# A state-space layer with routed experts: choice by pair sums, gate weights made in the tiles, and another order of the work

### What is the reference?

```python
xB = einsum('bsd,nd->bsn', x, B)
state = tanh(state @ A.T + xb_t)                    # scan over the sequence
y = einsum('bsn,dn->bsd', states, C) + D * x + x
x2 = layernorm(x + layernorm(y) * gamma + beta)

scores = sigmoid(x2 @ router_weight.T)              # 8 experts in 2 groups of 4
choice = scores + correction_bias
group_scores = top_k(choice.reshape(-1, 2, 4), 2)[0].sum(-1)
group_idx = top_k(group_scores, 1)[1]
masked = where(score_mask > 0, choice, 0.0)         # the mask of the best group
topk_idx = top_k(masked, 2)[1]
topk_w = scores[topk_idx] / (scores[topk_idx].sum(-1) + 1e-20)
routed = sum over the two e of topk_w * (silu(x2 @ w_gate[e]) * (x2 @ w_up[e])) @ w_down[e]
shared = (silu(x2 @ sw_gate) * (x2 @ sw_up)) @ sw_down
out = layernorm(x2 + routed + shared)
```

### What does the change do?

The choice takes the largest of the twelve sums of two scores, in place of group masks, a top-8 and codes; `pick16` marks the pair whose sum is the greatest. The rows carry the tanh of the logits to the tiles, and the two gate weights are made there by VectorE; `weigh` on GpSimd is gone. A new step, `least_chosen`, tests once for all tokens that the lesser chosen score is positive. The residual additions move from VectorE to GpSimd, behind its constants. The scaling and splitting of the down weights moves into the first pass of the second scan, its high part from ScalarE to VectorE. In a tile iteration `t` comes ahead of `u`; the roots of a pair of tiles come ahead of the sends of the pair before. The last period and the first table are ordered anew, three small instructions join the table's first part, and the queue of loads has another order.

```diff
@@ plan @@
-            for i in range(NT + 8):
+            for i in range(NT + 5):
...
-                out = of("gp", 1) * (i % 2) + of("u", 1) + of("us", 1) + of("uh", 1) + of("v", 2) + of("ve", 2) + of("t", 0) + of("te", 0)
-                out += of("vl", 2) + of("d", 3) + of("dz", 3)
-                z, y = i - 3, i - 4
-                if 0 <= z < NT and ENDS[end_of[z]][-1] == z:
-                    out.append(("rr", end_of[z]))
-                if 0 <= y < NT and ENDS[end_of[y]][-1] == y:
-                    out += [("o", j) for j in ENDS[end_of[y]]] + [("os", j) for j in ENDS[end_of[y]]]
+                out = of("gp", 1) * (i % 2) + of("t", 0) + of("te", 0) + of("u", 1) + of("us", 1) + of("uh", 1)
+                out += of("v", 2) + of("ve", 2) + of("vl", 2) + of("d", 3) + of("dz", 3)
...
+                out += ended("rr", 3, False) + ended("o", 4, True) + ended("os", 5, True)
...
-        scan(T4)
+        scan(2)
+        put(("dm", 0), ("ds", 0), ("dc", 0), ("dl", 0))
+        scan(2)
         put(("A", 0), ("M", 0), ("r", 0), ("S", 0), ("b", 0), ("B", 0), ("R", 0))
         scan(T4)
-        put(("dm", 0), ("A", 1), ("ds", 0), ("X", 0, 0), ("X", 0, 1))
+        put(("A", 1), ("X", 0, 0), ("X", 0, 1))
...
+        def last_period(p):
...
+            put(("M", p), ("r", p), ("P", o))
+            for half in range(2):
+                put(("Y", g, half), ("T", g, half), ("K", g, half))
+            put(("E", o), *[("V", o, t) for t in range(T4)])
+            put(("S", p), ("U", n), ("s", n), ("L", g), ("Q", g), ("U", n + 1), ("s", n + 1))
+            put(("b", p), ("H", n), ("W", n), ("D", g), ("P", g), ("H", n + 1), ("W", n + 1), ("Z", n), ("E", g), ("Z", n + 1))
+            put(("V", g, 0), ("V", g, 1), ("B", p), ("R", p), ("V", g, 2), ("V", g, 3), ("X", p, 0), ("X", p, 1))
...
         g, n = G - 1, 2 * G - 2
-        put(("P", g - 1))
-        for half in range(2):
-            put(("Y", g, half), ("T", g, half), ("K", g, half))
-        put(("E", g - 1), *[("V", g - 1, t) for t in range(T4)])
+        put(*[("N", 0, part) for part in range(5)])
+        put(("Y", g, 0), ("T", g, 0), ("K", g, 0))
+        put(*[("N", 0, part) for part in range(5, PARTS)])
+        put(("Y", g, 1), ("T", g, 1), ("K", g, 1))
         put(("U", n), ("s", n), ("L", g), ("Q", g), ("U", n + 1), ("s", n + 1))
-        put(*[("N", 0, part) for part in range(PARTS)])
-        put(("H", n), ("H", n + 1), ("W", n), ("D", g), ("Z", n), ("W", n + 1), ("w", g))
-        amid = {0: [("P", g)], 1: [("E", g), *[("V", g, t) for t in range(T4)], ("Z", n + 1)]}
+        put(("H", n), ("W", n), ("H", n + 1), ("D", g), ("Z", n), ("W", n + 1), ("meet", 0))
+        amid = {0: [("P", g)], 1: [("E", g), ("Z", n + 1), *[("V", g, t) for t in range(T4)]]}
         amid.update({2 + part: [("N", 1, part)] for part in range(PARTS)})
+        amid[2 + PARTS] = [("least", 0)]
@@ loads, before and after the tiles @@
-            load_x(0)
-            load_x(1)
+            for n in range(4):
+                load_x(n)
...
-            sp.dma_start(C_sb[:, :, :], C.rearrange("(k p) n -> p k n", p=P)).then_inc(Cr_in, 16)
-            sp.dma_start(rw_sb[:, :], router_weight).then_inc(Cr_in, 16)
-            load_x(2)
-            load_x(3)
             load_weights(0)
             load_x(4)
             load_weights(1)
             load_x(5)
+            sp.dma_start(C_sb[:, :, :], C.rearrange("(k p) n -> p k n", p=P)).then_inc(Cr_in, 16)
+            sp.dma_start(rw_sb[:, :], router_weight).then_inc(Cr_in, 16)
+            load_x(6)
             sp.dma_start(D_bc[:, :], D.partition_broadcast(P)).then_inc(D_in, 16)
...
-            load_x(6)
             load_x(7)
...
+            sp.wait_ge(met_known, 1)
+            runs_met = sp.value_load(met[0:1, 0:1], min_val=0, max_val=1)
             for s in range(RING):
                 sp.wait_ge(out_sent[s], 16 * sum(1 for j in range(NT) if slot_of(j) == s))
-            sp.wait_ge(met_known, 1)
-            runs_met = sp.value_load(met[0:1, 0:1], min_val=0, max_val=1)
@@ VectorE @@
-            def residual(n):
-
-                dve.wait_ge(xT_turned, T4 * (n + 1))
-                tt(xres[:, n * T4:(n + 1) * T4, :], xres[:, n * T4:(n + 1) * T4, :],
-                   beta_bc[:, :].unsqueeze(1).to_broadcast([P, T4, DM]), ALU.add).then_inc(res_done, 1)
...
+            def by_pair(dst, of, T, op):
+
+                of = of.rearrange("p t (q a) -> p t q a", q=2)
+                dst = dst.rearrange("p t (q c) -> p t q c", q=2)
+                at = 0
+                for a in range(EPG - 1):
+                    n = EPG - 1 - a
+                    last = tt(dst[:, :, :, at:at + n], of[:, :, :, a:a + 1].to_broadcast([P, T, 2, n]), of[:, :, :, a + 1:EPG], op)
+                    at += n
+                return last
...
-                ranked(T4, th[:, tiles_, :], then)
-                for t in range(T4):
-                    then(nc.vector.max(top8[:, t, :], choice[:, t, :]), wait=(t == T4 - 1))
-                if g:
-                    dve.wait_ge(gates_ready, g)
-                then(tt(kept[:, :, :], choice[:, :, :], top8[:, :, 1:2].to_broadcast([P, T4, E]), ALU.is_ge))
-                then(tt(coded[:, :, :], kept[:, :, :], pow2[:, :].unsqueeze(1).to_broadcast([P, T4, E]), ALU.mult))
-                then(reduce(code[:, :], coded[:, :, :], AX_X, ALU.add))
-                tt(pick16[:, tiles_, :], code[:, :].unsqueeze(2).to_broadcast([P, T4, NC]),
-                   codes[:, :].unsqueeze(1).to_broadcast([P, T4, NC]), ALU.is_equal).then_inc(kept_ready, 1)
+                then(stt(choice[:, :, :], th_rows[:, tiles_, :], 0.5, chbias_bc[:, :].unsqueeze(1).to_broadcast([P, T4, E]),
+                         ALU.mult, ALU.add))
+                then(by_pair(sums[:, :, :], choice[:, :, :], T4, ALU.add))
+                then(reduce(best[:, :], sums[:, :, :], AX_X, ALU.max))
+                tt(pick16[:, tiles_, :], sums[:, :, :], best[:, :].unsqueeze(2).to_broadcast([P, T4, NC]), ALU.is_ge).then_inc(picked, 1)
...
+            def least_chosen():
...
+                then(stt(all_scores, th_rows, 0.5, chbias_bc[:, :].unsqueeze(1).to_broadcast([P, L, E]), ALU.mult, ALU.add))
+                then(by_pair(all_least, all_scores, L, ALU.min))
+                then(tt(all_least, all_least, pick16[:, :, :], ALU.mult))
+                then(reduce(all_scores[:, :, 0], all_least, AX_X, ALU.add))
+                then(reduce(least[:, 0:1], all_scores[:, :, 0], AX_X, ALU.min))
+                then(ts(least[:, 1:2], least[:, 0:1], 0.0, None, ALU.is_le))
+                tt(met_row[:, :], met_row[:, :], least[:, 1:2], ALU.max).then_inc(met_part, 1)
...
-            def down_low():
+            def down_split():
+                ts(wd16[:, 0, :, :], wd[:, 0:E, :], dscale[:, 0:1], None, ALU.mult).then_inc(dhigh_ready, 1)
                 dve.wait_ge(dhigh_ready, 1)
                 stt(wd16[:, 1, :, :], wd[:, 0:E, :], dscale[:, 0:1], wd16[:, 0, :, :], ALU.mult, ALU.subtract).then_inc(dlow_ready, 1)
...
-                dve.wait_ge(tgate_step, j // 2 + 1)
-                reduce(tw[:, j % 4:j % 4 + 2, :], tgate[:, j % 4:j % 4 + 2, :, :], AX_X, ALU.add).then_inc(tw_ready, 1)
+                step = j // 2 * GATE_STEPS
+                score, total_, two = tscore[:, j % 4:j % 4 + 2, :], ttotal[:, j % 4:j % 4 + 2], tw[:, j % 4:j % 4 + 2, :]
+                dve.wait_ge(tgate_step, step + 1)
+                reduce(score, tgate[:, j % 4:j % 4 + 2, :, :], AX_X, ALU.add).then_inc(tgate_step, 1)
+                dve.wait_ge(tgate_step, step + 2)
+                ts(score, score, 0.5, 0.5, ALU.mult, ALU.add).then_inc(tgate_step, 1)
+                dve.wait_ge(tgate_step, step + 3)
+                stt(total_, score[:, :, 0], 1e-20, score[:, :, 1], ALU.add, ALU.add).then_inc(tgate_step, 1)
+                dve.wait_ge(tgate_step, step + 4)
+                nc.vector.reciprocal(total_, total_).then_inc(tgate_step, 1)
+                dve.wait_ge(tgate_step, step + 5)
+
+                stt(two, score, u_inv[:, 0:1], total_.unsqueeze(2).to_broadcast([P, 2, 2]), ALU.mult, ALU.mult).then_inc(tw_ready, 1)
@@ GpSimd @@
             last.then_inc(diag_ready, 1)
 
+            for n in range(G):
+
+                pool.wait_ge(xT_turned, T4 * (n + 1))
+                nc.gpsimd.tensor_tensor(xres[:, n * T4:(n + 1) * T4, :], xres[:, n * T4:(n + 1) * T4, :],
+                                        beta_bc[:, :].unsqueeze(1).to_broadcast([P, T4, DM]), ALU.add).then_inc(res_done, 1)
+
...
-            def weigh(g):
...
             def scatter(g, t):
                 if t == 0:
                     pool.wait_ge(slots_ready, g + 1)
-                    pool.wait_ge(gates_ready, g + 1)
+                    pool.wait_ge(th_done, g + 1)
```

More of the change, by code:

```diff
@@ L83, in iterations, with ended @@
         def iterations():
-            for i in range(NT + 8):
+            for i in range(NT + 5):
                 def of(name, lag):
```

(122 more changed lines are left out.)

39 lines of the change are left out of this document (3 added, 36 removed).

### What does the profiler show before the change?

How to read it: one execution, slowest core, us unless ns; L and a number is a source line. 1 busy time by engine, 2 the same in 40 slices (tenths; PEclk the granted TensorE clock), 3 DMA queues, 4 the chain that set the end, 5 groups by cost and what they waited for, 6 DMA issues and landing times.

```text
span 329.4 us, 7484 instructions
## 1 busy us (share of the span) xinstructions
PE 262.6 (80%) x2253; PEld 219.4 (67%) x2253; DVE 236.5 (72%) x876; ACT 152.6 (46%) x343; POOL 157.1 (48%) x292
## 2 busy tenths in 40 slices
PE   5998998785989898986755788898888888888810
PEld 4897997675778787885634566676666666666600
DVE  4366979769688888898899258986666676776730
ACT  1464512562454554545361124555555555565520
POOL 3103003115657768686744342655654555555552
PEclk9999999597899999999769559999999999999975
DMA  6898920000303031220303780344445335330110
GB/s 182 265 289 272 375 76 2 0 2 0 132 2 132 10 123 54 78 98 36 132 2 130 204 284 37 111 118 115 137 142 143 117 94 142 106 107 28 49 39 5
DMA packets 20425, 36.00 MB, mean 109 GB/s; under 512 B 2836, under 2 KB 9501, under 8 KB 20384
## 3 DMA queue, kind: packets, MB, share of 16 engines
q1 hardware_dynamic: 15904, 22.69, 23.5%
q0 software_dynamic: 4480, 12.79, 10.3%
HBM read 19.20 MB, written 17.32 MB: 111 GB/s over the span
## 4 chain that ended last, share of the span: by engine, by line
PE 50%; DVE 15%; ACT 12%; issue 11%; SPq 6%; POOL 2%; DMA 2%; ACTq 0%; POOLq 0%; DVEq 0%
PE bank L683 20%; PE bank L622 7%; ACT xTt L854 7%; PE bank L634 4%; PE bank L524 4%; SPq L428 3%; PE bank L567 3%; PE bank L564 3%; PE bank L579 3%; ACT thT L866 3%; PE bank L531 2%; DVE st L1029 2%; DMA rows<-in_L_attn_x_dram 2%; DVE rows L1061 2%; ACT xT L836 2%
## 5 line engine op out<-in xcount | busy, mean ns | idle before, releaser
L683 PE MATMUL bank<-w,xTt 128*128 x480 | 66.3, 284 | 16.5 <-ACT xTt L854 13.6
L683 PEld LDWEIGHTS bank<-w,xTt 128*128 128x128 f16 x480 | 42.9, 101 | 38.9 <-issue 32.5
L1504 POOL DMA_INDIRECT out_dram<-xT,where x40 | 40.9, 1023 | 34.9 <-ACT xT L876 28.8
L1255 DVE SCALAR_TENSOR_TENSOR th_<-bank,tw,tsg 128x128 f32<-128x128 f32 x80 | 24.3, 346 | 31.6 <-ACT tsg L860 31.1
L860 ACT ACTIVATE tsg<-bank,g_un 128x256 f32<-128x256 f32 x40 | 19.0, 474 | 55.8 <-PE bank L683 55.8
L1490 POOL DMA_INDIRECT xs_dram<-rows,slot_i x32 | 33.6, 1050 | 18.4 <-issue 10.5
L524 PE MATMUL bank<-xT,BT 128*128 128x128 f32 x256 | 42.2, 290 | 0.0
L1447 POOL TENSOR_TENSOR rstd<-mv,eps 128x2 f32<-128x2 f32 (+1 forms) x36 | 9.5, 265 | 56.7 <-DVE mv L1274 22.7
L524 PEld LDWEIGHTS bank<-xT,BT 128*128 128x128 f32 x256 | 36.1, 202 | 0.4
L713 PE MATMUL bank<-wd,thT 128*128 x240 | 33.1, 275 | 0.6 <-DVE thT L1260 0.6
L1451 POOL TENSOR_TENSOR rstd<-rstd,neghalf 128x2 f32<-128x2 f32 (+1 forms) x36 | 30.9, 858 | 0.6
(11 more groups left out here) (201 smaller groups left out, 560.5 us busy)
## 6 DMA issues: line engine op xcount, KB each, us to landing
xT<-xs_dram SPq DMA_DIRECT2D x40, 262.0 KB, 2.9
rows<-in_L_attn_x_dram SPq DMA_DIRECT2D x7, 512.0 KB, 6.6
xs_dram<-cmp SPq DMA_DIRECT2D x1, 3144.0 KB, 14.5
wd<-in_L_ffn_w_down_dram SPq DMA_DIRECT2D x1, 1024.0 KB, 9.6
out_dram<-xT,where POOLq DMA_INDIRECT x40, 2.9
rows<-in_L_attn_x_dram SPq DMA_DIRECT2D x2, 256.0 KB, 3.1
xs_dram<-rows,slot_i POOLq DMA_INDIRECT x32, 3.0
xs_dram<-cmp SPq DMA_DIRECT2D x1, 262.0 KB, 16.3
```

The lines of the kernel that those rows point to most:

```text
L683: last = pe.matmul(ps_tu(j)[:, r, :, :].rearrange("p w i -> p (w i)"), xTt[:, j % 2, 2 * px + k, :], w16[:, pw, bass.ds(e, 1), k, :, :].re ...
L1255: stt(th_[:, j % 2, r, :], ps_tu(j)[:, r, 1, :], tw[:, j % 4, r:r + 1], tsg[:, j % 2, r, :], ALU.mult, ALU.mult).then_inc(th_ready, 1)
L1504: nc.gpsimd.indirect_dma_start(out=out_rows, out_offset=bass.IndirectOffsetOnAxis(ap=where[:, j:j + 1], axis=0), in_=trow(j)[:, DM:2 * DM] ...
```

### How fast was the old version?

| what | value |
|---|---|
| median of three runs | 329.15 us |
| the profiled execution | 331.08 us |
| its span in the trace | 329.4 us |
| busy, TensorE matmul | 262.6 us (80%) |
| busy, VectorE | 236.5 us (72%) |
| busy, GpSimd | 157.1 us (48%) |
| busy, ScalarE | 152.6 us (46%) |
| chain that ended last | PE 50%, DVE 15%, ACT 12%, issue 11% |
| 99 to 115 us (a steady period) | PE 14.26, DVE 14.10 of 16 us |
| 165 to 181 us (after the last period) | PE 8.43, DVE 14.59 of 16 us |
| 181 to 190 us (first tiles) | granted clock of TensorE 0.50 |
| 220 to 240 us (steady tiles) | PE 17.59, DVE 14.05 of 20 us |

### What was expected?

TensorE and VectorE both nearly bind eight periods, VectorE alone the turn-over, TensorE forty tiles. Gains of 4, 4, 5, 3 and 3 sum to 19 us, less 4 for GpSimd's residuals: 329 − 19 + 4 = 314 us, range 303 to 324.

### Did it help?

Slower: a run takes 3.1% more time than it did.

The changed kernel takes 339.77 us (median of ten runs, 339.11 to 342.16) against 329.9 us before on the same chips; the ratio is 1.0307, 95% interval 1.0272 to 1.0342: slower by 3.1%. All ratios here compare fast runs alone, where a run counts as slow when it is over 1.5% above the fastest of its kernel. The profiled execution took 340.05 us, its span is 338.3 us against 329.4.

What follows compares the result with a forecast made beforehand.

Steps and rivals of the forecast that it cites:

- VectorE has room in the earlier place, since the additions go to GpSimd: Before the periods: the down weights' scaling and splitting fits on VectorE there, as the residual additions leave it; 4 us taken.
- 4 us for GpSimd's slowness: Allowance against the gains: the residual additions on GpSimd may take back some 4 us.
- The slower case that was named: GpSimd's eight additions take about 35 us, hold the first reciprocal root some 18 us; 333 us if VectorE binds tiles; slower 0.07.
- 4 us from taking the scaling off the first periods' chain: First periods: the down weights' longest reduction (2.17 us) and low part (2.35 us) leave the chain, for 4 us.
- The choice gives back 0.8 us in each of five periods: Steady periods: choice falls from 2.7 to about 1.1 us; perhaps 0.8 us back each, as TensorE soon binds: 4 us.
- 5 us at the turn-over: At 165 us, where VectorE works alone: two shorter choices, and ranks and scatters put earlier, gain about 5 us.
- Net 3 us in the tiles: Routed tiles: earlier turning hides 10.4 us of waits, against five more short VectorE instructions per pair; net 3 us.
- 3 us in the end: End: last reciprocal roots no longer queue behind two sends, and the flag is read before the last store lands: 3 us.

### Why was the prediction wrong?

The prediction was 314 us, 303 to 324, and faster; the kernel became 3.1% slower, 339.77 us against 329.9.

**The main cause.** GpSimd's eight residual additions, 22 us from 29.4 to 51.3 us, held up the splitting of the weights on VectorE by 12.2 us, and in the changed order the reduction and scaling of the down weights, 7.4 us from its start to the end of its low part, stood behind that splitting and ahead of the first moments (VectorE's first statistics for a norm, with which the periods begin). TensorE waited 15.3 us for it in the middle of the scan, and the first moments started at 64.08 us in place of 46.45. Each half of this was shown by undoing it: with the additions back on VectorE the kernel took 331.34 us, with the scaling back in its old place 332.38 us, with both 325.77 us, which is 1.1% faster than the kernel before (0.3% to 1.9%), and the first moments were back at 46.51 us. In the kernel before, the additions alone moved to GpSimd made 335.09 us, 2.1% slower.

**"VectorE has room in the earlier place, since the additions go to GpSimd."** This is the step that failed. It counted the additions as work that leaves VectorE, and allowed 4 us for GpSimd's slowness. What was missing is that an addition on GpSimd can stop VectorE: six instructions of 0.17 to 2.62 us became longer by 1.8 to 2.2 us each, about the 2.38 us that one addition usually takes. Cut into pieces of a quarter, 0.73 us each by the median, the additions lengthened the same instructions by only 0.2 to 0.5 us. The Trainium skill, in "SBUF — State Buffer", section "Who interferes with whom", says that VectorE and GpSimd share a pair of ports as "an exclusive lock", held for the whole instruction, for VectorE's two-port modes and, against a GpSimd instruction that reads SBUF, for instructions with two inputs there, and that reductions do not contend. The traces agree: a reduction beside the short additions took 2.27 us, as without them (2.25), while a copy ahead of it grew from 0.17 to 0.69 us and a split behind it from 2.35 to 2.70. By that rule the conflict could have been read ahead from the plan: splits and additions lay in the same 20 us.

**The slower case that was named** had the right engine and the wrong path. It feared that the additions would take GpSimd 35 us, at 620 ns for each 128 elements, and make it late for the first reciprocal root. GpSimd was done at 51.3 us and stood idle for 15.5 us before that root; its additions took 22 us. At 620 ns per 128 elements they would have made 40 us, so the 35 was also a slip; between that row and an addition of 1,024 elements (2.38 us) lie about 2 ns per element, an estimate over two kinds of instruction, so that most of the 620 ns is not per element. Only in the run with 32 short additions did VectorE wait for the root, for 4.9 us.

**"4 us from taking the scaling off the first periods' chain."** The 4 us are there, but not for the move: in the run with both parts undone, from the first group's up products to the seventh's took 91.3 us against 95.4 before, with the scaling in its old place, and 3.7 us of that lie in the first two periods. That run has, among other things, the shorter choice and both halves of the split on VectorE; what gives the 4 us was not tried. The new place itself lost time: with the additions on VectorE in both runs, the early scaling shortened the first two periods by 1.0 us (32.4 to 31.4), but put the first moments 8.6 us later, and the kernel took 331.34 us against 325.77.

**"The choice gives back 0.8 us in each of five periods."** The choice shrank as forecast, from 2.7 to 1.05 us, and gave nothing: a steady period is 14.72 us before (109.44 to 124.16) and after (106.19 to 120.91). TensorE is busy 14.26 and 14.25 of 16 us. Time freed on VectorE there only became waiting of VectorE; this is read from the traces, no run tried it.

**"5 us at the turn-over"** (from the seventh group's up products to the first tile's). It became 2.8 us longer. The shorter choice was outweighed by the order: the last group's moments and most of the first table now come ahead of the last group's turning, and TensorE stands idle for 8.6 us. With the old order of these steps alone put back, the turn-over took 26.9 us in place of 30.4; the times of the two kernels, 337.48 and 339.77 us, do not settle it, since the intervals of their ratios overlap. The step that failed is taking a step put earlier as a gain without asking what it is put ahead of.

**"Net 3 us in the tiles."** Right in kind and too small; it was to be what turning the rows earlier gains, less five more VectorE instructions per pair of tiles. TensorE's wait for the copied turned rows went from 13.6 us in all tiles to 0.5. A steady pair of tiles went from 6.13 us to 5.59 (from 257.25 to 313.12 us, ten pairs). The five instructions that make the weights take 18.6 us of VectorE, near the 19 forecast, but one of them, the reduction of 3.7 us, was there before: four are new, 14.9 us. In steady tiles the chain that ended last was up products on TensorE for 52% of its time; now it runs through VectorE, busy 17.7 of 20 us, and from it through GpSimd's root and ScalarE's scaling, copy and sigmoid back to VectorE; from 200 to 300 us ScalarE waits 25.5 us for that root, where it waited 1.2 before. TensorE is still busy 18.96 of 20 us, but is not on that chain. The stage from the first tile's up products to the last's is 7.4 us shorter; part of that is no merit of the order, since before, the first three tiles ran at the lower level of the clock, granted 0.50 (2.75 us for twelve products, where 1.48 is usual).

**"3 us in the end."** It became 2.4 us longer. The last root still waits behind two sends, those of an earlier pair, and four sends, not two, come after it: 6.9 us from the last root's start to the end of the last send, 5.2 before. Reading the flag ahead of the last stores changed nothing: 6.2 us from the last send to the end of the span, as before. This too is read from the traces; no run tried the end by itself.

### What carries over to other kernels?

Before work moves from VectorE to GpSimd, look at what VectorE does in the same stretch of the trace: beside a GpSimd addition, a copy, scaling or two-input operation in SBUF can wait for the whole of GpSimd's instruction, however short it is itself, so the move can cost more than the work that leaves: here 12.2 us of waits against 3.6 us of additions that left the way to the first moments. A reduction or a read from PSUM beside it kept its length in these traces. And a step put earlier in an order that all engines follow must be priced by what waits behind it on each engine; an engine that is idle on average has no room if its one long queue ends where the step is put.

### What did the runs show of the hardware?

A VectorE instruction of 0.17 us took 2.29 us beside GpSimd's additions, while one of 0.14 us on a single element per partition was not touched. The wait scales with GpSimd's instruction: about 2 us for additions of 1,024 elements (2.38 us each), 0.2 to 0.5 us for 256. It goes both ways: two of the eight additions took 3.47 and 4.65 us, and the longest of the short ones 3.04 us, where half took 0.73 or less. A reduction (2.27 us) and a read from PSUM (1.66 us) beside the short additions kept their lengths. After 15.3 us without a matrix product TensorE ran at the lower of its two levels (1.2 of 2.4 GHz) up to about 63 us, where four products that take 0.61 us took 1.06; the mean granted clock from 49 to 66 us was 0.58.
